# A planned attention and FFN kernel gets new tables for its order of work

## The diff under test

Only the scheduler's inputs and its reading of them change. The favours become eight per kind, each for an eighth of the steps of that kind, where there were two for the halves. The hop between engines becomes one number for the engine that receives, and each step's result gets an extra delay by the engine that makes it. Durations of most steps are replaced. The arrival times of loads are replaced, and each is now an absolute time: steps of one kind follow each other, so the old entries were added up, as the code below shows. The steps themselves, their operands and their number stay as they are, and so do which engine does each of them, the order of the groups in the second pass and the warm-up matmuls.

```diff
@@ -24,26 +24,83 @@
 
 
 PATIENCE = {
-    'gpsimd': 400, 'scalar': 100, 'tensor': 100,
+    'gpsimd': 50, 'scalar': 0, 'sync': 200, 'tensor': 100, 'vector': 50,
 }
...
+    'attn_copy': (3000, -3000, 1000, 80000, 80000, 80000, 80000, -80000),
+    'bias': (20000, 0, 80000, 0, 20000, 20000, 20000, -40000),
+    'bias_in': (-3000, 80000, 80000, -300, -20000, -20000, -20000, -20000),
+    'bias_v': (10000, 10000, -79500, 3000, 80000, -20000, -1000, 0),
...
@@ -71,8 +128,9 @@
 
 
 
-    HOP, HOP_TO_PE = 200.0, 290.0
-    HOP_SAME = 80.0
+    HOP = {"tensor": 145.0, "scalar": 37.0, "vector": 36.0, "gpsimd": 79.0, "sync": 27.0}
+    LATE = {"tensor": 163.0, "scalar": 100.0, "vector": 78.0, "gpsimd": 38.0}
+    HOP_SAME = 30.0
 
...
@@ -85,7 +143,7 @@
         after = [a for a in after if a is not None]
         if kind in self.last:
             after.append(self.last[kind])
-        self.steps[step] = (engine, ns, after, banks, frees, late)
+        self.steps[step] = (engine, ns, after, banks, frees, late or self.LATE.get(engine, 0.0))
         self.last[kind] = step
...
@@ -123,7 +181,8 @@
         urgency = {}
         for k in steps:
             n = seen[k[0]] = seen.get(k[0], 0) + 1
-            urgency[k] = behind[k] + self.favour.get(k[0], (0, 0))[2 * n > kinds[k[0]]]
+            favour = self.favour.get(k[0], (0,))
+            urgency[k] = behind[k] + favour[(n - 1) * len(favour) // kinds[k[0]]]
         end, free_at, inputs_at = {}, {}, {}
...
@@ -133,7 +192,7 @@
             t = 0.0
             for a in after:
                 if steps[a][0] != engine:
-                    hop = self.HOP_TO_PE if engine == "tensor" else self.HOP
+                    hop = self.HOP.get(engine, 0.0)
                 else:
                     hop = 0.0 if a[0] == k[0] or engine == "tensor" else self.HOP_SAME
                 t = max(t, end[a] + hop)
...
@@ -175,7 +234,7 @@
             end[k] = t + ns + late
             if frees is not None:
                 for b in held.pop(frees):
-                    bank_free[b] = (end[k] + self.HOP, k)
+                    bank_free[b] = (end[k] + self.HOP["tensor"], k)
...
@@ -225,43 +284,43 @@
 
     all_stacks = [by_stack(n) for n in range(4 * T)]
 
-    arrivals = {"x_in": [2700, 4200, 5700, 7200] + [8700] * 4, "w_in": [4300, 5800, 7300, 8800],
-                "bias_in": [6100, 7200], "rope_in": [8100], "bo_in": [10700]}
+    arrivals = {"x_in": [3000, 5250, 11700, 11700] + [13100] * 4, "w_in": [4750, 5100, 8500, 14800],
+                "bias_in": [9000, 9050], "rope_in": [9800], "bo_in": [14100]}
     for kind, times in arrivals.items():
-        for n, ns in enumerate(times):
-            p.add((kind, n), f"dma_{kind}{n}", float(ns))
+        for n, (before, ns) in enumerate(zip([0] + times, times)):
+            p.add((kind, n), f"dma_{kind}{n}", float(ns - before))
     for i in range(3):
-        p.add(("turn_w", i), "tensor", 700.0, [("w_in", i)], banks=1)
+        p.add(("turn_w", i), "tensor", 437.0, [("w_in", i)], banks=1)
         p.add(("w_copy", i), "scalar", 478.0, [("turn_w", i)], frees=("turn_w", i))
-    p.add(("turn_w", 3), "tensor", 430.0, [("w_in", 3)], banks=1)
+    p.add(("turn_w", 3), "tensor", 437.0, [("w_in", 3)], banks=1)
     p.add(("w_copy", 3), "scalar", 478.0, [("turn_w", 3), ("w_copy", 2)], frees=("turn_w", 3))
...
         p.add(("v", t), "tensor", 860.0, [("qk", t), ("w_copy", 2)], banks=1)
         p.add(("bias_v", t), "vector", 335.0, [("v", t), ("bias_in", 1)], frees=("v", t))
         cos_dve = t in COS_BY_DVE
         if cos_dve:
-            p.add(("rope_cos", t), "vector", 600.0, [("bias", t), ("rope_in", 0), at("rope_sum", t - 2)])
-        p.add(("rope", t), "gpsimd", 1700.0 if cos_dve else 2830.0, [("bias", t), ("rope_in", 0), at("rope_sum", t - 2)])
+            p.add(("rope_cos", t), "vector", 1144.0, [("bias", t), ("rope_in", 0), at("rope_sum", t - 2)])
+        p.add(("rope", t), "gpsimd", 1700.0 if cos_dve else 2970.0, [("bias", t), ("rope_in", 0), at("rope_sum", t - 2)])
         p.add(("rope_sum", t), "vector", 600.0, [("rope", t), ("rope_cos", t) if cos_dve else None, at("rest", t - 2)])
         spread = t in SPREAD_BY_DVE
-        p.add(("p1", t), "scalar", 530.0 if spread else 1380.0, [("rope_sum", t), at("turn_stack", 4 * (t - 2) + 3)])
-        p.add(("rest", t), "vector", 660.0, [("p1", t), at("p3", t - 2)])
+        p.add(("p1", t), "scalar", 660.0 if spread else 1240.0, [("rope_sum", t), at("turn_stack", 4 * (t - 2) + 3)])
...
@@ -271,12 +330,12 @@
     N = len(weight_pieces)
     p.add(("rounding_begins", 0), "clock", ROUND_AT)
     for n in range(N):
-        p.add(("raw", n), "sync", 100.0, [at("rounded", n - 2), ("rounding_begins", 0)], late=2500.0)
-        p.add(("exponent", n), "vector", 240.0, [("raw", n), at("round", n - 2)])
-        p.add(("magic", n), "vector", 240.0, [("exponent", n)])
-        p.add(("round", n), "gpsimd", 1780.0, [("magic", n)])
-        p.add(("check", n), "vector", 240.0, [("round", n), at("rounded", n - 1)])
-        p.add(("rounded", n), "gpsimd", 841.0, [("check", n)])
+        p.add(("raw", n), "sync", 420.0, [at("rounded", n - 2), ("rounding_begins", 0)], late=2100.0)
+        p.add(("exponent", n), "vector", 265.0 if weight_pieces[n][0] < 2 else 200.0, [("raw", n), at("round", n - 2)])
+        p.add(("magic", n), "vector", 265.0 if weight_pieces[n][0] < 2 else 200.0, [("exponent", n)])
+        p.add(("round", n), "gpsimd", 2040.0 if weight_pieces[n][0] < 2 else 1500.0, [("magic", n)])
+        p.add(("check", n), "vector", 265.0 if weight_pieces[n][0] < 2 else 200.0, [("round", n), at("rounded", n - 1)])
+        p.add(("rounded", n), "gpsimd", 970.0 if weight_pieces[n][0] < 2 else 690.0, [("check", n)])
     for u, (c, g) in enumerate(units):
...
@@ -284,44 +343,44 @@
             p.add(("max", u, m), "tensor", w / 2.4 + 3.0,
                   [*stacks[:4 * (t + 1)], flat(pieces, first_piece, n - 1, "max"),
                    flat(pieces, first_piece, n - MAX_AHEAD, "taken")], banks=1)
-            p.add(("taken", u, m), "vector", w / 0.96 + 70.0, [("max", u, m), at("neg", u - 2)], frees=("max", u, m))
+            p.add(("taken", u, m), "vector", w * 1.05 + 145.0, [("max", u, m), at("neg", u - 2)], frees=("max", u, m))
         for n in range(first_far[u], first_far[u + 1]):
             p.add(("far", n), "tensor", 430.0, stacks, banks=2)
             p.add(("far_taken", n), "vector", 1132.0, [("far", n), at("neg", u - 2)], frees=("far", n))
         p.add(("neg", u), "vector", 520.0, [("taken", u, len(pieces[u]) - 1), at("far_taken", first_far[u + 1] - 1),
                                             at("shift", u - 2)])
-        p.add(("shift", u), "tensor", 150.0, [("neg", u)], banks=1)
-        p.add(("shift_copy", u), "scalar", 478.0, [("shift", u), at("shift_in", u - 2)], frees=("shift", u))
-        p.add(("shift_in", u), "sync", 200.0, [("shift_copy", u)], late=2300.0)
+        p.add(("shift", u), "tensor", 430.0, [("neg", u)], banks=1)
+        p.add(("shift_copy", u), "scalar", 480.0, [("shift", u), at("shift_in", u - 2)], frees=("shift", u))
+        p.add(("shift_in", u), "sync", 1300.0, [("shift_copy", u)], late=1250.0)
     for v, u in enumerate(SECOND_PASS):
         c, g = units[u]
         for m, (j, pair, q0) in enumerate(exps[v]):
             e, n = first_exp[v] + m, first_pv[v] + j
-            p.add(("score", v, m), "tensor", 2 * (C - q0) / 2.4 + 6.0,
+            p.add(("score", v, m), "tensor", 20.0 + 0.8 * (C - q0),
                   [("shift_in", u), flat(exps, first_exp, e - 1, "score"),
                    flat(exps, first_exp, e - 2, "exp")], banks=2)
-            p.add(("exp", v, m), "scalar", 2 * (C - q0) / 1.2 + 51.0,
+            p.add(("exp", v, m), "scalar", 75.0 + 1.645 * (C - q0),
                   [("score", v, m), flat([e[::2] for e in exps], first_pv, n - 2, "pv")], frees=("score", v, m))
             if pair == 1:
                 if j >= TC * c:
                     p.add(("mask", v, j), "gpsimd", 600.0, [("exp", v, m)])
-                p.add(("pv", v, j), "tensor", 940.0 * (C - q0) / C,
+                p.add(("pv", v, j), "tensor", 143.0 + 1.665 * (C - q0),
                       [("exp", v, m), ("mask", v, j) if j >= TC * c else None,
                        ("bias_v", TC * (c + 1) - 1), ("o_copy", v - 1) if v and j == 0 else None],
                       banks=1 if j == 0 else 0)
-        p.add(("o_copy", v), "scalar", 478.0, [("pv", v, exps[v][-1][0]), at("turn_o", v - 2)], frees=("pv", v, 0))
-        p.add(("turn_o", v), "tensor", 440.0, [("o_copy", v), ("turn_w", 3)], banks=1)
-        p.add(("norm", v), "vector", 630.0, [("turn_o", v), at("norm", v - 1)], frees=("turn_o", v))
+        p.add(("o_copy", v), "scalar", 466.0, [("pv", v, exps[v][-1][0]), at("turn_o", v - 2)], frees=("pv", v, 0))
+        p.add(("turn_o", v), "tensor", 411.0, [("o_copy", v), ("turn_w", 3)], banks=1)
```

(59 more changed lines are left out.)

44 lines of the change are left out of this document (24 added, 20 removed), and 10 rows, old and new, of the table FAVOUR.

## The computation

```python
def attn(x):                      # x: layernorm of the input, [1, 1024, 256]
    xq, xk, xv = x @ Wq.T + bq, x @ Wk.T + bk, x @ Wv.T + bv   # 16 heads of 16
    xq, xk = rope(xq), rope(xk)
    scores = einsum('bqhd,bkhd->bhqk', xq, xk) / sqrt(16)
    attn = softmax(where(causal, -inf, scores))
    return einsum('bhqk,bkhd->bqhd', attn, xv) @ Wo.T + bo

def ffn(x):                       # weights rounded to float8_e4m3fn
    gate = silu((x @ f8(gate_w)) * gate_scale)          # [1024, 768]
    up = (x @ f8(up_w)) * up_scale
    return ((gate * up) @ f8(down_w)) * down_scale

x = x + attn(layernorm(x))
x = x + ffn(layernorm(x))
```

## Where the time went without the edit

| | before |
|---|---|
| median of 3 runs | 244.95 us (244.76 to 245.33) |
| the profiled execution's own time | 245.83 us |
| its span in the profile | 244.1 us |
| TensorE busy | 214.7 us (88%) |
| VectorE busy | 193.0 us (79%) |
| ScalarE busy | 150.7 us (62%) |
| GpSimd busy | 126.4 us (52%) |
| mean granted TensorE clock | 0.978 |

### Its profile

One profiled execution on the slowest core, in us unless ns is written; L12 is line 12 of the kernel. 1 busy time (PEld: TensorE's weight loads), 2 busy tenths in 40 slices (PEclk: granted clock), 3 DMA queues, 4 the chain that ended last, 5 costly groups with the idle time before them and its releaser, 6 DMA issues.

```text
span 244.1 us, 4568 instructions
## 1 busy us (share of the span) xinstructions
PE 214.7 (88%) x1453; PEld 113.5 (46%) x1453; DVE 193.0 (79%) x562; ACT 150.7 (62%) x225; POOL 126.4 (52%) x157
## 2 busy tenths in 40 slices
PE   7675997789997999899997899999988999999970
PEld 3324785353464353333323333443342348888870
DVE  5289699999999899999899999999870235867522
ACT  3216998489578587576654567576759865264420
POOL 3079458254763289964373435556450154364654
PEclk9997999999999799999999999999999999999996
DMA  5960000000200002001201001000000000000202
GB/s 166 214 159 0 3 1 3 0 1 5 66 1 1 3 7 62 0 1 36 62 4 38 0 21 24 24 21 24 21 1 3 0 0 5 0 0 3 86 0 86
DMA packets 10121, 7.04 MB, mean 29 GB/s; under 512 B 4243, under 2 KB 9939, under 8 KB 10099
## 3 DMA queue, kind: packets, MB, share of 16 engines
q1 hardware_dynamic: 9682, 6.43, 9.3%
q10 hardware_dynamic: 416, 0.33, 0.4%
HBM read 5.58 MB, written 1.05 MB: 27 GB/s over the span
## 4 chain that ended last, share of the span: by engine, by line
PE 55%; DVE 20%; issue 9%; ACT 5%; POOL 4%; DMA 2%; SPq 2%; POOLq 1%; DVEq 0%; ACTq 0%
PE ps L1155 12%; PE ps L1195 9%; PE ps L1138 9%; PE ps L1107 8%; DVE max_junk L921 7%; PE ps L1094 4%; DVE maxes L926 4%; PE ps L1206 4%; PE ps L1177 3%; PE ps L1075 2%; DMA x_sb<-in_L_attn_x_dram 2%; ACT probs L762 2%; DVE maxes L936 2%; DVE rest L872 1%; ACT q_stack L753 1%
## 5 line engine op out<-in xcount | busy, mean ns | idle before, releaser
L762 ACT ACTIVATE probs<-ps 128x1024 f32<-128x1024 f32 (+3 forms) x96 | 74.2, 811 | 32.8 <-PE ps L1138 30.4
L921 DVE CUSTOM_DVE_ANT_0 max_junk<-ps,causal_sb 128x128 bf16<-128x128 f32 (+3 forms) x128 | 58.5, 480 | 1.2 <-PE ps L1107 0.9
L1107 PE MATMUL ps<-k_stack,q_stack 96*128 96x512 bf16 (+3 forms) x184 | 51.3, 331 | 4.6 <-DVE maxes L926 2.0
L1138 PE MATMUL ps<-q_stack,k_stack 98*128 98x512 bf16 (+3 forms) x192 | 45.3, 328 | 4.2 <-DVE maxes L921 1.7
L1155 PE MATMUL ps<-probs,v_ones 128*32 128x512 f32 (+3 forms) x384 | 41.4, 504 | 0.4 <-POOL probs L698 0.3
L698 POOL TENSOR_SCALAR_AFFINE_SELECT probs<-probs 128x512 f32<-128x512 f32 x32 | 20.6, 644 | 37.9 <-ACT probs L762 37.7
L926 DVE TENSOR_REDUCE maxes<-ps 128x1 f32<-128x512 f32 x56 | 38.2, 683 | 2.4 <-PE ps L1107 2.4
L1107 PEld LDWEIGHTS ps<-k_stack,q_stack 96*128 96x128 bf16 x184 | 15.9, 97 | 40.7 <-DVE maxes L921 17.2
L1138 PEld LDWEIGHTS ps<-q_stack,k_stack 98*128 98x128 bf16 x192 | 15.7, 98 | 26.0 <-ACT probs L762 9.1
L706 POOL TENSOR_TENSOR fl<-fuse,fh 128x512 fp32r<-128x512 f32 x12 | 15.5, 1300 | 12.4 <-ACT fh L801 12.4
L997 DVE SCALAR_TENSOR_TENSOR gated<-tanh_sb,ps 128x512 f32<-128x512 f32 x12 | 8.2, 687 | 16.0 <-ACT tanh_sb L795 16.0
(11 more groups left out here) (97 smaller groups left out, 380.7 us busy)
## 6 DMA issues: line engine op xcount, KB each, us to landing
out_dram<-out_sb SPq DMA_DIRECT2D x4, 256.0 KB, 2.1
w_raw<-in_L_ffn_gate_w_dram SPq DMA_DIRECT2D x4, 192.0 KB, 2.4
w_raw<-in_L_ffn_up_w_dram SPq DMA_DIRECT2D x4, 192.0 KB, 2.4
w_raw<-in_L_ffn_down_w_dram SPq DMA_DIRECT2D x6, 128.0 KB, 2.1
x_sb<-in_L_attn_x_dram SPq DMA_DIRECT2D x1, 512.0 KB, 3.8
x_sb<-in_L_attn_x_dram SPq DMA_DIRECT2D x2, 128.0 KB, 3.2
w_in<-in_L_attn_Wq_dram SPq DMA_DIRECT2D x1, 256.0 KB, 3.5
w_in<-in_L_attn_Wk_dram ACTq DMA_DIRECT2D x1, 256.0 KB, 3.9
```

Of the source, the lines that this page charges most:

```text
L762: nc.scalar.activation(probs[:, k % 2, 2 * pair:2 * pair + 2, q0:C], ps[:, b0:b1 + 1:b1 - b0, q0:C], ACT.Exp, scale=SCALE).then_inc(exp_do ...
L921: nc.vector.tensor_tensor_reduce(out=max_junk[:, k % 4, 0:w], in0=ps[:, bank, 0:w], in1=causal_sb[:, C - w:C], scale=1.0, scalar=-3.0e38, ...
L1107: nc.tensor.matmul(ps[:, bank[0], 0:w], q_stack[0:STACK, g * G + h, t * P:(t + 1) * P], k_stack[0:STACK, g * G + h, k0:k0 + w], start=True ...
L1138: last = nc.tensor.matmul(ps[:, bank[i], q0:C], k_stack[0:ROWS, h, j * P:(j + 1) * P], q_stack[0:ROWS, h, c * C + q0:(c + 1) * C], start=T ...
```

## Forecast, written ahead of the run

TensorE was taken to bound the kernel for most of its span, with VectorE the tight partner from 25 to 175 us. 245.0 - 2.0 (start) - 3.5 (gaps filled) = 239.5 us, range 235.0 to 244.5 us.

## Measured

Slower: a run takes 5.1% more time than it did.

The changed kernel takes 257.15 us (median of 4 runs, 256.05 to 259.85) against 244.91 us (244.76 to 245.33): ratio 1.0513, 95% interval 1.0431 to 1.0595. It is slower by 12.2 us. The medians here take in all executions, the ratios leave out those more than 1.5% above the fastest of the same kernel.

The account below looks back on a forecast made before the run.

Parts of the forecast that it names:

- the way to the other side: Rival: stretched durations and stops of in-order engines start TensorE's unbroken block 1.5 us later, 246.5 us; chance of slower 0.13.
- No operation changes, so that work stays; only the idle time can be won.: Whole kernel: TensorE's 206.19 us of work after the first 12 us stays; about 18.8 us idle are open.
- 2 us back at the start: Start: corrected arrivals have the third projection weight at 8.5 us, not 17.4, ending a 3.13 us wait; 2 us won.
- VectorE comes out of the crowded stretch 1.5 us later: VectorE, tight from 25 to 175 us, ends that late as durations stretch, delaying TensorE's unbroken block equally; 246.5 us.
- Work moved earlier fills the gaps: Later tiles prepared sooner open work for TensorE's gaps; a quarter of the remaining 14.1 us idle, 3.5 us won.

## Review

### Why the prediction was wrong

The forecast was 239.5 us, from 2 us won at the start and 3.5 us won by filling TensorE's gaps; measured were 257.15 us against 244.91 us. Neither term came, and the way to the other side, which the forecast named and sized at 1.5 us, took 11 to 12 us.

**The main cause.** No step was added, so the order itself is slower: it is laid by a table whose durations do not hold in the order it yields. The table says 239.2 us for the new order and 252.5 us for the old one; the chip gave spans of 255.5 and 244.1 us. The loss is made in two places, read at the closing times of the eight groups of row maxima, which VectorE takes from TensorE's scores. Up to the fourth group the new order loses 6.9 us, from the fourth to the sixth 7.3 us, and behind the sixth it wins 2.8 us back. In the first place VectorE's steps are stretched beside GpSimd: with one of them, a subtraction, replaced in both kernels by a step that isn't stretched, the fourth group closed at 85.6 and 81.9 us, and the 6.9 us fell to 3.7. The second place lies in how the steps are laid: that stretch lasted 52.4 to 53.2 us in the changed kernel and in four variants of it (matmuls on zeros added, the subtraction cut, the subtraction replaced, the weight rounding moved back), and 45.3 to 45.5 us wherever the old order stood there with its late rounding, behind the new opening too. Which steps make it was not separated.

**"No operation changes, so that work stays; only the idle time can be won."** TensorE's matmuls are the same 1453, but its busy time grew from 214.7 to 222.2 us, at a mean granted clock of 0.953 instead of 0.978, and its idle time within the span grew from 29.4 to 33.3 us. The forecast took TensorE as the bound and had VectorE's share in its rows (95% busy from 25 to 175 us), but called it a partner. Up to the sixth group, which closes at 144.6 us instead of 130.4 us, the new order has VectorE busy for 129.3 us instead of 116.5. That is not the whole account: with the rounding of the FFN weights moved back, VectorE was busy 122.4 us up to there, and the sixth group closed at 144.1 us all the same.

**"2 us back at the start."** The arrivals were indeed added up in the old table, and the third weight is now turned at 9.47 us instead of 17.15 us, without the 3.13 us wait. But the first group of maxima closed 7.7 us later, at 56.3 us. With the changed kernel's order up to the second group and the old order behind it, the kernel took 249.92 us against 246.40 us: the opening loses 3.5 us instead of winning 2.

**"The measured durations stretch, and VectorE comes out of the crowded stretch 1.5 us later."** This is the term that was mis-sized: the last group of maxima closed 11.7 us later. The subtraction that forms the remainder (`rest`), a VectorE step with both inputs in SBUF, has a median of 0.42 us a call in the old order and 0.92 us in the new one, because the new order puts it beside GpSimd's multiplications. With it replaced by a statistics step of the same length that GpSimd doesn't stretch, the new order took 251.10 us (ratio 1.021 instead of 1.0513) and the old one 242.79 us (ratio 0.9868): this one step is worth 1.7 points of the 5.1%, about 4 us, known to about 1 point. The Trainium skill, page "SBUF — State Buffer", section "SBUF: two separate sides", describes an exclusive lock on a port pair that VectorE and GpSimd share: of a VectorE instruction with two SBUF inputs and a GpSimd instruction that reads SBUF, the one that starts first holds it for the whole instruction. The trace agrees: a stretched call of 256 columns ended about 0.28 us after the GpSimd step beside it, one of 96 columns about 0.11 us after it, so that both lost what was left of GpSimd's step, mostly 0.65 us.

**"Work moved earlier fills the gaps", 3.5 us.** The gaps grew instead. Moving work earlier costs where it lands on a tight engine. With only the rounding of the FFN weights moved to the new order's early places, the old order took 258.23 us against 245.34 us (ratio 1.0537): 10.0 us more VectorE work and 13.9 us more GpSimd work between the second and the fifth group made that stretch 12.0 us longer, and 3.6 us less VectorE work between the sixth and the eighth made that one 0.3 us shorter, as TensorE was busy for 45.75 of its 47.3 us.

**The clock,** which the forecast put at nothing, carries a part. With extra matmuls on zeros where TensorE stood, two executions kept a mean clock of 0.982 and 0.987 and took 254.50 and 253.95 us; two at 0.970 took 257.79 and 258.51 us. The ratio fell from 1.0513 to 1.034, so about 1.7 points go with the clock and 3.4 do not. The stretch from the fourth to the sixth group lasted 52.4 us with its clock at 0.97 and 52.6 us at 0.90, so the gain lies elsewhere or comes only in executions that were not profiled.

**What stays open.** The parts don't add up, and may overlap: about 1.7 points for the stretched subtraction, 1.7 for the opening, which holds that subtraction, and 1.7 for the clock. Early rounding alone loses 12.9 us in the old order, yet with the rounding put back late the new order took 260.38 us (ratio 1.0561) and gained nothing. The corrected arrivals were not run alone, nor the new favours with the old table. Why the table is 8 us too long for the old order is open too.

### What to carry to other kernels

A duration read from a trace belongs to what ran beside it there. Before a planner may change the overlap, give it the rule that stretches a step, or test its length for a few orders against the chip: here six orders had errors from -8 to +24 us, where the largest gain it promised was 13.3 us. Judge a reordering stretch by stretch, at steps that both orders have: work added where an engine is tight cost more than its length here (10.0 us made 12.0), and the same work taken out of an order that was laid around it brought nothing (6.9 us less on VectorE, 0.5 us won).

### What the runs showed of the hardware

- A VectorE step with both inputs in SBUF waits for the end of the GpSimd step beside it, whatever its own width: the calls of 256 columns ended about 0.28 us after that end and those of 96 columns about 0.11 us. Narrowing such a step does not cut the wait. It can also fall to GpSimd: beside two calls of the changed kernel that took 0.41 us each, at 43.9 us, GpSimd's multiplication took 1.52 us, its longest.
- The statistics step, with one SBUF input of the same 256 columns, took 0.40 to 0.43 us in all its 16 calls in place of the subtraction, 12 of them beside GpSimd in the changed order, and the bias addition, which reads PSUM and one SBUF tensor, took 0.65 to 0.69 us in both kernels. The normalization, a step with one SBUF tensor input, was stretched: 0.40 us at its shortest and 1.23 us at its longest.
- An early loss need not reach the end whole. With the subtraction replaced, 6.5 us won at the first group were still 6.4 us at the end; with the new opening ahead of the old order, 8.2 us lost at the first group were 3.8 us at the fourth and 4.4 us at the end.
